# A column copy in SBUF in place of one gather in 32 in layer 2 of a graph network, and the root term made at the end

### What is the reference?

```python
def _egnn_conv(x, src, dst, edge_attr, W_msg, W_edge, W_root, b):
    msg = x[src] @ W_msg + edge_attr @ W_edge
    agg = jax.ops.segment_max(msg, dst, num_segments=x.shape[0])
    agg = jnp.where(jnp.isneginf(agg), 0.0, agg)
    return agg + x @ W_root + b
h  = jnp.maximum(_layernorm(x, axis=-1), 0.0)
c1 = leaky_relu(_egnn_conv(h,  src, dst, edge_attr, *layer1))
c2 = leaky_relu(_egnn_conv(c1, src, dst, edge_attr, *layer2))
return x + c2
```

### What does the change do?

In groups of eight blocks of layer 2 (48 groups, all but the last seven blocks), the last tile of 128 edges of the eighth block is not gathered from the table in DRAM. Instead c1 is kept turned in SBUF (97 partitions, one column for each node, the last partition all ones), the 128 source numbers are loaded into SBUF, ScalarE reads 64 of them into registers and copies 64 columns one by one, VectorE does the other 64, and TensorE multiplies the 96x128 tile that results by W_msg, straight into the PSUM bank. Between the layers ScalarE makes the turned copy in place of the copy of the root term, and the projection makes only y. The root term of layer 2 is made by TensorE from the turned copy after the last edge block, into PSUM. The loops over the edges hold two iterations of the old loop in one.

```diff
-        root = sb("root", [P, NCOL, D], F32)
+        c1_t = sb("c1_t", [D + 1, NBLK * BLOCK], F32)
+        picked = sb("picked", [D, P], F32)
+        picked_idx = sb("picked_idx", [1, P], I32)
...
+        def picked_tile(k, s, t, full, q):
+
+            return k == 1 and full and q == 1 and s == 3 and t == TPB - 1
+
+        def gathered_before(k, s, i, q, v):
+
+            if k == 0 or s < 3:
+                return i * (16 * TPB)
+            return v * (16 * (2 * TPB - 1)) + q * (16 * TPB)
+
+        ACT_PICKS = {0: (0, 16), 1: (16, 24), 2: (40, 24)}
+        DVE_PICKS = {1: (64, 16), 2: (80, 16), 3: (96, 16), 4: (112, 16)}
+
+        def load_picked_nodes(engine, first, count):
+            _, node = nc.values_load_multi_w_load_instructions(
+                picked_idx[0:1, first:first + count], engines=[engine], min_val=0, max_val=NBLK * BLOCK - 1,
+                skip_runtime_bounds_check_because="a source is a node number, below the columns of the table")
+            return node
...
+            def quad(i, q, v):
                 for p in range(2):
-                    step(i, p, [TPB, TPB])
-            step(ITERS, 0, [TPB, TPB])
-            step(ITERS, 1, [LAST_TILES])
+                    step(i, p, [TPB, TPB], q, v)
+
+            quad(0, 0, 0)
+            quad(1, 1, 0)
+            with eng.Fori(1, ITERS // 2) as v:
+                quad(v * 2, 0, v)
+                quad(v * 2 + 1, 1, v)
+            quad(ITERS - 1, 0, ITERS // 2)
+            step(ITERS, 0, [TPB, TPB], 1, ITERS // 2)
+            step(ITERS, 1, [LAST_TILES], 1, ITERS // 2)
...
+                    if k == 1 and full and q == 0 and p == 0:
+                        wait(sp, s_picked_act, v)
+                        wait(sp, s_picked_dve, v)
+                        sp.dma_start(picked_idx[:], src_run[:, bass.ds(v * (8 * BLOCK) + (8 * BLOCK - P), P)]
+                                     ).then_inc(s_picked_idx, 16)
...
+                            if picked_tile(k, s, t, full, q):
+                                continue
...
-                wait(pe, s_feat_t_copied, a)
+                wait(pe, s_c1_kept, a)
...
-                wait(pe, s_root_copied, a - 1)
                 for t in range(TPB):
-                    mm = pe.matmul(ps_node[s][:, t // 2, t % 2, :], feat_t[1][:, t * P:(t + 1) * P],
-                                   w_node[1][:], start=True, stop=True)
+                    mm = pe.matmul(ps_node[s][:, t // 2, t % 2, 0:D], feat_t[1][0:D, t * P:(t + 1) * P],
+                                   w_node[1][0:D, 0:D], start=True, stop=True)
                 mm.then_inc(s_projected, 1)
+
+            def project_root2(a, s):
+
+                wait(pe, edges[1].node_steps, 3 * a - 4)
+                kept = c1_t[:, a * BLOCK:(a + 1) * BLOCK].rearrange("f (p t) -> f t p", t=TPB)
+                for t in range(TPB):
+                    mm = pe.matmul(ps_root[s][:, t, :], kept[:, t, :], w_node[1][:, D:2 * D], start=True, stop=True)
+                mm.then_inc(s_root2, 1)
...
+                        has_picked = picked_tile(k, s, TPB - 1, full, q)
+                        wait(pe, m.gathered[s], gathered_before(k, s, i, q, v) + 16 * (count - has_picked))
+                        if has_picked:
+                            wait(pe, s_picked_act, v + 1)
+                            wait(pe, s_picked_dve, v + 1)
                         for t in range(count):
+                            if picked_tile(k, s, t, full, q):
+                                pe.matmul(ps_msg[b][0:D, t * P:(t + 1) * P], w_node[1][0:D, 0:D], picked[:],
+                                          start=False, stop=False)
+                                continue
...
-            pe.wait_ge(s_root_copied, NBLK)
+            pe.wait_ge(s_c1_kept, NBLK)
             over_edges(pe, form_messages(1))
+            pe.wait_ge(s_c1_ones, 1)
+            for a in range(NBLK):
+                project_root2(a, a % 2)
...
+                act.activation(c1_t[0:D, bass.ds(a * BLOCK, BLOCK)].rearrange("f (p t) -> f t p", t=TPB),
+                               ps_c1_t[0:D, :].rearrange("f (t p) -> f t p", t=TPB), ACT.Copy).then_inc(s_c1_kept, 1)
...
-                act.activation(columns(root, a).rearrange("p (h t) d -> p h t d", h=2),
-                               ps_node[s][:, :, :, D:2 * D], ACT.Copy).then_inc(s_root_copied, 1)
...
+                def pick(first, count, last):
+                    node = load_picked_nodes(mybir.EngineType.Activation, first, count)
+                    for j in range(count):
+                        ins = act.activation(picked[:, first + j:first + j + 1], c1_t[0:D, bass.ds(node[j], 1)],
+                                             ACT.Copy)
+                    if last:
+                        ins.then_inc(s_picked_act, 1)
+
+                def step(i, p, tiles, q, v):
                     for b, count in enumerate(tiles):
                         n, w = i * 4 + 2 * p + b, count * P
+                        full = not (isinstance(i, int) and i >= ITERS - 1)
+                        picks = k == 1 and full and 2 * q + p in ACT_PICKS
+                        if picks and b + p + q == 0:
+                            wait(act, s_picked_idx, v * 16 + 16)
+                            wait(act, m.messages, v * 8)
                         wait(act, m.mask_spread, n + 1)
                         wait(act, m.scanned, n - 1)
                         act.activation(mask_all[b][:, 0:w], ps_mask[b][0:D, 0:w], ACT.Copy
                                        ).then_inc(m.mask_copied, 1)
+                    if picks:
+                        pick(*ACT_PICKS[2 * q + p], 2 * q + p == 2)
...
+                def pick(first, count, last):
+                    node = load_picked_nodes(mybir.EngineType.DVE, first, count)
+                    for j in range(count):
+                        ins = dve.tensor_copy(picked[:, first + j:first + j + 1], c1_t[0:D, bass.ds(node[j], 1)])
+                    if last:
+                        ins.then_inc(s_picked_dve, 1)
+
+                def step(i, p, tiles, q, v):
                     for b, count in enumerate(tiles):
                         n, w = i * 4 + 2 * p + b, count * P
                         if k == 0:
...
+                        if k == 1 and not (isinstance(i, int) and i >= ITERS - 1):
+                            z = q * 4 + 2 * p + b
+                            if z in DVE_PICKS:
+                                pick(*DVE_PICKS[z], z == 4)
+                            if z == 0:
+                                wait(dve, s_picked_idx, v * 16 + 16)
...
-                    if k == 0:
-                        wait(dve, s_root1, a + 1)
-                    dve.tensor_tensor(work[:], work[:], ps_root[s] if k == 0 else columns(root, a), ALU.add
+                    wait(dve, s_root1 if k == 0 else s_root2, a + 1)
+                    dve.tensor_tensor(work[:], work[:], ps_root[s], ALU.add
...
+            dve.memset(c1_t[D:D + 1, :], 1.0).then_inc(s_c1_ones, 1)
...
+        "src_run": src_pad.reshape(1, -1),
```

More of the change, by code:

```diff
@@ L61, in wait, with build @@
     eng.wait_ge(sem, value)
-def build(nc, x, src_t, dst_t, dst_run, ea_t, weights, out, N, E):
+def build(nc, x, src_t, src_run, dst_t, dst_run, ea_t, weights, out, N, E):
     D = x.shape[1]
@@ L72, in build @@
     LAST_TILES = cdiv(E - (EBLK - 1) * BLOCK, P)
-    assert EBLK == 4 * ITERS + 3 and NBLK % 4 == 1 and D == 96 and DE == 32 and NCOL <= P
+    assert EBLK == 4 * ITERS + 3 and ITERS % 2 == 1 and NBLK % 4 == 1 and D == 96 and DE == 32 and NCOL <= P
     NPAIR = cdiv(EBLK, 2)
@@ L206, in build @@
         s_y_copied = sem("y_copied")
-        s_root_copied = sem("root_copied")
+        s_c1_kept = sem("c1_kept")
+        s_c1_ones = sem("c1_ones_made")
+        s_root2 = sem("layer2_root_made")
+        s_picked_idx = sem("picked_idx_loaded")
+        s_picked_act = sem("columns_picked_by_scalar")
+        s_picked_dve = sem("columns_picked_by_vector")
         s_y2_stored = [sem(f"y_stored{s}") for s in range(2)]
@@ L264, in over_edges @@
         def over_edges(eng, step):
-            for p in range(2):
-                step(0, p, [TPB, TPB])
-            with eng.Fori(1, ITERS) as i:
+            def quad(i, q, v):
                 for p in range(2):
-                    step(i, p, [TPB, TPB])
-            step(ITERS, 0, [TPB, TPB])
-            step(ITERS, 1, [LAST_TILES])
+                    step(i, p, [TPB, TPB], q, v)
[7 more added lines that the diff above has]
+            step(ITERS, 1, [LAST_TILES], 1, ITERS // 2)
         PAIRS_OF = [cdiv(NPAIR, 2), NPAIR // 2]
@@ L319, in load_edges @@
                 m = edges[k]
-                def step(i, p, tiles):
-                    q, n, w = i * 2 + p, i * 4 + 2 * p, len(tiles)
+                def step(i, p, tiles, q, v):
+                    n, w = i * 4 + 2 * p, len(tiles)
+                    full = not (isinstance(i, int) and i >= ITERS - 1)
                     for b in range(2):
```

(15 more changed lines are left out.)

### What does the profiler show before the change?

One profiled execution on the slowest core, in us unless ns is written; L12 is line 12 of the kernel. 1 busy time (PEld: TensorE's weight loads), 2 busy tenths in 40 slices (PEclk: granted clock), 3 DMA queues, 4 the chain that ended last, 5 costly groups with the idle time before them and its releaser, 6 DMA issues. The chain is left out here.

```text
span 4274.3 us, 47653 instructions
## 1 busy us (share of the span) xinstructions
PE 3581.6 (84%) x11065; PEld 1634.5 (38%) x11065; DVE 1588.6 (37%) x1883; ACT 927.9 (22%) x1717; POOL 3171.7 (74%) x3348
## 2 busy tenths in 40 slices
PE   7999999999999999998778888888888888888850
PEld 5444444444444444444643333333333333333320
DVE  6444444444444444444522222222222222222224
ACT  3222222222222222222322222222222222222210
POOL 5777777777777777776767777777777777777766
PEclk7555555555555555555855555555555555555555
DMA  4333333333333333333233333333333333333332
GB/s 145 92 91 94 94 90 93 94 90 93 94 91 92 94 94 90 94 94 88 74 78 94 90 93 94 92 92 94 94 90 93 94 91 93 94 91 92 94 81 70
DMA packets 266615, 393.51 MB, mean 92 GB/s; under 512 B 124685, under 2 KB 137412, under 8 KB 266602
## 3 DMA queue, kind: packets, MB, share of 16 engines
q0 software_dynamic: 106432, 163.69, 19.6%
q10 hardware_dynamic: 60226, 159.96, 9.6%
q1 hardware_dynamic: 99944, 69.72, 6.1%
HBM read 223.90 MB, written 169.17 MB: 92 GB/s over the span
## 5 line engine op out<-in xcount | busy, mean ns | idle before, releaser
L362 POOL DMA_INDIRECT rows<-y_table,idx x3126 | 2954.1, 945 | 972.6 <-issue 950.8
L744 DVE TENSOR_TENSOR_SCAN run<-mask_all,run,pair_a 96x512 f32<-96x512 bf16 x780 | 994.7, 1275 | 2488.4 <-PE pair_a L514 2488.4
L514 PE MATMUL pair_a<-ea_sb,w_edge 32*96 32x512 f32 x1564 | 1576.9, 1109 | 0.0
L512 PE MATMUL pair_a<-ident,rows 128*96 128x128 f32 x3126 | 839.6, 424 | 378.3 <-DMA rows<-y_table,idx 370.8
L512 PEld LDWEIGHTS pair_a<-ident,rows 128*96 128x96 f32 x3126 | 500.7, 188 | 1120.8 <-issue 1088.8
L639 ACT ACTIVATE run_rows<-pair_c 128x384 f32<-128x384 f32 (+1 forms) x782 | 383.8, 491 | 2006.6 <-PE pair_c L531 2006.6
L531 PE MATMUL pair_c<-ident,run 96*128 96x96 f32 x3126 | 683.5, 379 | 106.7 <-DVE run L744 106.7
L633 ACT ACTIVATE mask_all<-pair_b 96x512 bf16<-96x512 f32 (+1 forms) x782 | 463.5, 593 | 1076.9 <-PE pair_b L506 1075.9
L531 PEld LDWEIGHTS pair_c<-ident,run 96*128 96x128 f32 x3126 | 484.8, 220 | 511.2 <-issue 303.5
L506 PE MATMUL pair_b<-mask_row,big_row 1*96 1x512 bf16 (+1 forms) x782 | 508.0, 650 | 13.5 <-DMA mask_row<-mask_table 13.5
L514 PEld LDWEIGHTS pair_a<-ea_sb,w_edge 32*96 32x96 f32 x1564 | 305.5, 254 | 279.8 <-issue 279.8
(11 more groups left out here) (79 smaller groups left out, 484.8 us busy)
## 6 DMA issues: line engine op xcount, KB each, us to landing
run_table<-run_rows ACTq DMA_DIRECT2D x392, 384.0 KB, 2.4
rows<-y_table,idx POOLq DMA_INDIRECT x3126, 2.5
ea_sb<-edge_attr_t SPq DMA_DIRECT2D x390, 128.0 KB
idx<-src_tiles SPq DMA_DIRECT2D x392, 4.0 KB, 1.6
mask_row<-mask_table SPq DMA_DIRECT2D x390, 2.0 KB
y_table<-y_sb SPq DMA_DIRECT2D x25, 192.0 KB, 1.9
x_sb<-x_pad SPq DMA_DIRECT2D x12, 384.0 KB, 3.9
y_table<-y_sb ACTq DMA_DIRECT2D x12, 384.0 KB, 2.4
```

Source lines behind the costliest of these rows:

```text
L362: return pool.indirect_dma_start(out=dst, out_offset=None, in_=table, in_offset=bass.IndirectOffsetOnAxis(ap=index, axis=0))
L512: pe.matmul(ps_msg[b][0:D, t * P:(t + 1) * P], rows[s][:, t, :], ident[:], is_transpose=True, start=(t == 0), stop=False)
L514: pe.matmul(ps_msg[b][0:D, 0:w], w_edge[k][s * DE:(s + 1) * DE, :], ea_sb[s * DE:(s + 1) * DE, 0:w], start=False, stop=True).then_inc(m.me ...
L744: dve.tensor_tensor_scan(run[b][:, 0:w], mask_all[b][:, 0:w], ps_msg[b][0:D, 0:w], 0.0 if first else run[1 - b][:, BLOCK - 1:BLOCK], ALU.m ...
```

### What were the times without the change?

| | before |
|---|---|
| median of 3 executions | 4273.69 us (4272.95 to 4275.29) |
| span of the profiled execution | 4274.3 us |
| PE busy | 3581.6 us (84%) |
| POOL busy | 3171.7 us (74%) |
| DVE busy | 1588.6 us (37%) |
| ACT busy | 927.9 us (22%) |

### What did the forecast say?

GpSimd's gathers were taken to set the pace in layer 2's edges, TensorE close behind. Leaving out 48 x 1.248 = 60 us gave 4214 us; some 8 us for slowed gathers and the fill made it 4222 us, range 4211 to 4325.

### Did it help?

The kernel now needs 1.5% less time.

The changed kernel takes 4209.4 us (median of 4 runs, 4207.9 to 4214.0) against 4273.3 us (4272.6 to 4275.3): a ratio of 0.9852, with a 95% interval of 0.984 to 0.9864. That is 63.9 us less. The lower end of the predicted range, 4211 us, was 1.6 us too high.

The account below looks back on a forecast made before the run.

Parts of the forecast that it names:

- main term: Edges of layer 2: 48 gathers fewer at 1.248 us each save 60 us, if nothing else becomes later.
- 8 us taken off: Some 8 us less gain, for gathers slowed by VectorE's small copies and the fill of the ones row at the start.
- moved root term: Nodes between the layers and at the end go by their gathers too, so moving the root term costs nothing.
- TensorE's slack: Layer 2 edges: 3.7 us of waiting and four row buffers absorb some 2 us delay, under 38.7 us for 31 gathers.
- the sum of 4214 us: Whole kernel: the time after 60 us of gathers are saved, if nothing else becomes later.
- The price of a column: Register load plus one-column copy, assumed 0.22 us; ScalarE's 24 overrun by 0.9 us, VectorE's 16 by 0.6, twice in eight blocks.
- The other side: Columns at 0.3 us overrun by 5.2 us in eight blocks; TensorE needs 41.4 us, giving 4346 us; slower by over 0.2%: 0.31.

### Why was the prediction right in its direction and missed its range?

**The cause.** The time went down because layer 2 makes 48 indirect gathers fewer, and GpSimd's gathers, 1.248 us each from start to start, set the pace of the edges. With those gathers put back and the column copies taken out the kernel took 4268.6 us against 4209.4 us: 59.2 us. With the gathers left out and no columns copied it took 4209.7 us. The trace puts 60.7 us of the saving between the first and the last gather of layer 2. The prediction's main term, 48 x 1.248 = 60 us, was right. It missed by two terms beside it: 8 us taken off for costs that did not come, and nothing put down for the moved root term, which gained.

**TensorE's slack.** The prediction gave TensorE 3.7 us of waiting for rows in eight blocks, so that it would stay ahead of 31 gathers. After the change 2.2 us were left. Of the 1.5 us that went, 1.25 us are one gather less in eight blocks. The rest, some 0.25 us, is more work of TensorE: the product with the copied columns keeps TensorE busy for 0.64 us, where the turning of a gathered tile, which it replaces, takes 0.27. The step held.

**The 8 us taken off: the first step that failed.** From the sum of 4214 us the prediction went up by 8 us, to 4222, for gathers slowed by VectorE's small copies and for the fill of the row of ones at the start. Neither cost anything that can be seen: gathers took 943 ns in layer 2 with the copies and 944 before them. The fill took 10.7 us of VectorE, and the gathers during it took 0.94 to 0.95 us. The first end gather of layer 1 began at 2028.2 us, against 2029.6 before; in the other traces of kernels with the fill it began between 2027.1 and 2036.2 us, so the 1.4 us are scatter and no gain.

**The moved root term put at nothing: the second step that failed.** The prediction said that the moved root term costs nothing, which was right, and looked for no gain there. With all gathers in place and no copies, the rest of the change (root term at the end, turned copy, longer loops) made the kernel faster by 0.16% (0.07% to 0.25%), 3 to 11 us. Of this the trace shows 3.1 us in the 100 end gathers of layer 2 (126.4 us for 129.5): before, 21 of them began inside VectorE's addition of the root term from SBUF and took 4.1 us longer in all; with the root term in PSUM 21 began inside it and took 0.94 or 0.95 us each. Against this stand 1.0 us more in gathers that began in the last addition. With x read from SBUF in the root term's place some gathers were lengthened there again (13, by 2.0 us in all), but the stage took 126.5 us all the same, for the gathers began at other points of VectorE's work. So the operand explains which gathers got shorter, and not the total of the stage. What makes up the rest of the 3 to 11 us was not found; the 2 us that are left between 4214 and 4209 us lie within the scatter of the runs.

The lower end of the range had been put at 4211 us, only 3 us under the sum without costs, so that these few us were enough to pass it. When a stage is restructured, the low end needs room for it.

**The price of a column: too high, but not in the sum.** The prediction assumed 0.22 us for a register load with its copy. From this it concluded that slices of 24 and 16 columns would overrun the gaps and delay TensorE by some 2 us in eight blocks, which TensorE's 3.7 us of waiting would take up; so no term of the 4222 us came from it. The trace shows 0.117 us in VectorE (16 copies in 1.87 us, their register loads hidden under the scan before) and 0.144 us in ScalarE (1.02 us of loads and 2.44 us of copies for 24). ScalarE's slices left at least 0.4 us of their gaps, and three of VectorE's four at least 0.5 us. The fourth just fits, with a median of 0.23 us left: it lies in a gap of 2.1 us, which the prediction had at 2.9 us from the kernel before. At 0.22 us a column it would have been overrun by 1.4 us. TensorE's longest wait for a scan stayed at 0.5 us. Copies made for nobody moved the time from 4268.6 to 4269.2 us; leaving the copies out of the changed kernel gave 4209.7 against 4209.4 us. No delay can be seen.

In the trace one copy alone takes 150 ns in VectorE and 192 ns in ScalarE; neighbours overlap, and the pace is 117 and 102 ns. The Trainium skill, "ScalarE: Activation LUTs", section "What ACT_TABLE_LOAD costs", gives an ACTIVATE with immediate scale and bias 186 ns and 0.833 ns for each element, and an overlap of about 93 ns between neighbours. The trace agrees: 192 ns for one, and 2.44 us for 24, where an estimate from the page's figures is 2.35 us.

**The other side.** The prediction's way to a slower kernel was columns of 0.3 us, and it priced it at 4346 us, which is above the 4325 us at which its range ended. With every slice made twice a column does cost 0.30 us in both engines (4.8 us for 16, 7.3 us for 24), and the kernel took 4505.6 us. The mechanism is real and the price was 160 us too low: the prediction counted VectorE's overruns and little for ScalarE, while the mask copies that stand behind ScalarE's slice made the next scans late as well. TensorE came about 8 us later in eight blocks (6.0 us more for the group, and the 2.2 us of slack), not 5.2. Part of this may be the loading of instructions (2.06 MB with every slice made twice, 0.13 MB in the changed kernel); the two were not told apart. So the changed kernel has filled its gaps and has little left in them.

### What carries over to other kernels?

Where one engine's issue of gathers is the pace, a small share of the rows can go another way, through registers and one-column copies in engines that idle, as long as each slice fits into one idle gap between two instructions of the path. Judge a slice by the gap, not by the engine's busy share, and by the shortest gap of the changed kernel: with a gather left out the next scan comes earlier, and one gap went from 2.9 to 2.1 us. VectorE, busy for 46% of the span, and ScalarE, busy for 30%, took these slices at no cost that can be seen, and twice as much cost 7% of the kernel (4505.6 against 4209.4 us). Price tiny instructions at their pace in a row, not by the duration of a single one.

### What did the runs show of the hardware?

A gather that starts while VectorE runs an operation with both operands in SBUF takes longer, in these traces by some 0.12 us less than that operation has still to run. Timeline of the end stage, kernel before:

```profile
4208.20 0.56 DVE L789 TENSOR_TENSOR work<-work,root 128x384 f32<-128x384 f32 x1
4208.26 1.32 POOL L362 DMA_INDIRECT agg<-run_table,end_row  x1 [0.30 <-issue]
...
4209.58 0.56 DVE L804 TENSOR_TENSOR y_sb<-feat,x_sb 128x384 f32<-128x384 f32 x1 [0.22 <-DVE feat L794]
4209.88 1.07 POOL L362 DMA_INDIRECT agg<-run_table,end_row  x1 [0.30 <-issue]
```

and kernel after, where the addition reads the root term from PSUM:

```profile
4149.32 0.56 DVE L876 TENSOR_TENSOR work<-work,ps_count 128x384 f32<-128x384 f32 x1
4149.49 0.94 POOL L400 DMA_INDIRECT agg<-run_table,end_row  x1 [0.30 <-issue]
...
4155.55 0.56 DVE L891 TENSOR_TENSOR y_sb<-feat,x_sb 128x384 f32<-128x384 f32 x1 [0.24 <-DVE feat L881]
4155.73 1.20 POOL L400 DMA_INDIRECT agg<-run_table,end_row  x1 [0.30 <-issue]
```

With 0.50 us of the operation to go, the gather took 1.32 us, with 0.38 us 1.20, and with 0.26 us 1.07, in place of 0.94; started inside the operation that reads PSUM it took 0.94. The end stages of both layers, before and after, bear this out. Of the gathers that began inside a VectorE `tensor_tensor` on SBUF alone, all 64 with 0.24 to 0.51 us of it to go were longer than 0.944 us by that time less 0.11 to 0.13 us; those with 0.13 us or less to go took 0.94 or 0.95 us, and so did the 29 that began together with the operation (0.58 to 0.60 us to go). Of the 50 that began inside the addition that reads PSUM, 23 of them with 0.25 to 0.52 us to go, none took over 0.95 us. The Trainium skill, "SBUF — State Buffer", section "SBUF: two separate sides", says that VectorE and GpSimd share a pair of SBUF ports, which the instruction that starts first holds to its end, and that a VectorE operation with two SBUF inputs takes it against a GpSimd operation that reads SBUF. These rows agree: each gather reads its row numbers from SBUF. Its warning there that an fp32 copy from SBUF to SBUF keeps GpSimd from writing descriptors makes no measurable difference for copies of one column: 3,072 of them left the gathers at 0.943 us.

The kernel with every slice made twice moved 2.06 MB on the instruction queue q14, against 0.13 MB. Ahead of the second 16 copies VectorE spent 1.10 us in issue, and ScalarE 1.42 us ahead of its second 24, where its first 24 needed 1.02; how much of this is register loads and how much the loading of instructions is not shown.
